# Four column blocks instead of three for the down product of a gated block on eight cores

## The diff under test

The middle block of 384 columns (7 pieces of 4 tiles, 768 KB each) is split into one of 256 columns (4 pieces of 7 tiles, 896 KB each) and one of 128 columns (2 pieces of 14 tiles, 896 KB each). The last block keeps its columns and cuts. The new third block adds up in PSUM bank 4. There is one more finish and one more store, and each finish but the first waits for the end of the one before it.

```diff
-DOWN_BLOCKS = ((0, 512, 4), (512, 384, 4), (896, 128, 14))
+DOWN_BLOCKS = ((0, 512, 4), (512, 256, 7), (768, 128, 14), (896, 128, 14))
...
-        DOWN_BANK = (6, 7, 2)
+        DOWN_BANK = (6, 7, 4, 2)
...
                 dve.wait_ge(piece_used, block_end[b] + 1)
+                if b:
+                    dve.wait_ge(out_ready, b)
                 link(V.tensor_tensor(scaled[:, 0:width], ps[:, DOWN_BANK[b], 0:width], down_scale[:, cols], ALU.mult))
                 V.tensor_tensor(x1[:, cols], scaled[:, 0:width], x1[:, cols], ALU.add).then_inc(out_ready, 1)
```

## What the kernel has to compute

```python
x = x + tanh(g_xattn[0]) * matmul(fake_quant(layernorm(x)), fake_quant(ctx_4096))
# ffn on y = layernorm(x), H = 1024, FF = 3584
hidden = silu(y @ (gate_t * gate_s[:, None]).T) * (y @ (up_t * up_s[:, None]).T)
out    = hidden @ (down_t * down_s[:, None]).T        # down_t: (1024, 3584) int32
x = x + tanh(g_ffn[0]) * out
```

## Baseline

| what | value |
|---|---|
| time, median of 3 runs | 158.12 us (157.73 to 159.07) |
| the profiled execution's own time | 157.55 us |
| its span, slowest core (all cores 153.8 to 155.8) | 155.8 us |
| TensorE matmul busy | 93.5 us (60%) |
| VectorE busy | 89.5 us (57%) |
| ScalarE busy | 78.7 us (51%) |
| DMA on the chain that ended last | 61% |
| moved, mean rate | 49.44 MB, 317 GB/s |

### Profiler output for the unedited kernel

The page is one execution under the profiler, slowest core; times in us unless marked ns, Lnnn a source line. Parts: engine busy times, 40 slices in busy tenths (PEclk is TensorE's granted clock), DMA queues, the critical chain, the costliest instruction groups (busy, mean ns, idle before and its releaser), DMA issues.

```text
span 155.8 us, 2001 instructions; the slowest of 8 cores (153.8 to 155.8 us)
## 1 busy us (share of the span) xinstructions
PE 93.5 (60%) x672; PEld 62.5 (40%) x672; DVE 89.5 (57%) x205; ACT 78.7 (51%) x112; POOL 4.8 (3%) x9
## 2 busy tenths in 40 slices
PE   0000399117999997566467547744755486746673
PEld 0000234005788886454355336533521132323352
DVE  0467899889689967446565386373654213422261
ACT  3039997528067856455554375354645324242360
POOL 1002007100000000000000000000000000000000
PEclk9999999975599999999999999999999999999999
DMA  3999999999999999999999999999999999999962
GB/s 110 262 263 326 315 334 351 324 343 343 339 337 362 320 343 343 339 349 334 328 347 347 337 351 332 301 311 345 337 356 343 330 367 349 333 327 306 317 226 69
DMA packets 8075, 49.44 MB, mean 317 GB/s; under 512 B 897, under 2 KB 1409, under 8 KB 3074
## 3 DMA queue, kind: packets, MB, share of 16 engines
q1 hardware_dynamic: 8066, 49.32, 94.8%
HBM read 48.79 MB, written 0.52 MB: 317 GB/s over the span
## 4 chain that ended last, share of the span: by engine, by line
DMA 61%; PE 15%; issue 11%; DVE 5%; ACT 5%; POOL 1%; POOLq 0%; DVEq 0%
DMA stage<-in_gate_up 32%; DMA stage<-in_down 29%; PE ps L271 6%; PE ps L244 6%; ACT w L315 3%; PE ps L254 1%; PE ps L292 1%; DVE x_row L534 1%; DVE stats L395 1%; ACT a_q L330 1%; ACT aT L335 1%; PE ps L233 1%; DVE w L440 1%; DVE scaled L482 0%; ACT y_parts L351 0%
## 5 line engine op out<-in xcount | busy, mean ns | idle before, releaser
L315 ACT CAST w<-stage 128x1024 f16<-128x1024 int32 (+6 forms) x48 | 44.8, 937 | 46.8 <-DMA stage<-in_gate_up 22.9
L271 PE MATMUL ps<-xT,w 128*128 128x256 f16 x448 | 54.5, 281 | 20.3 <-ACT w L315 19.3
L440 DVE CAST w<-stage 128x1024 f16<-128x1024 int32 (+6 forms) x48 | 29.8, 625 | 49.9 <-DMA stage<-in_gate_up 24.1
L271 PEld LDWEIGHTS ps<-xT,w 128*128 128x128 f16 x448 | 43.9, 101 | 30.8 <-ACT w L315 12.4
L292 PE MATMUL ps<-w,hid 128*128 128x512 f16 (+2 forms) x168 | 27.1, 309 | 14.7 <-ACT w L315 14.4
L292 PEld LDWEIGHTS ps<-w,hid 128*128 128x128 f16 x168 | 13.0, 98 | 28.9 <-ACT w L315 20.9
L367 ACT ACTIVATE silu<-gate,gs_eff 128x128 f32<-128x128 f32 x28 | 9.7, 393 | 8.2 <-DVE gate L453 8.1
L299 ACT ACTIVATE stage<-stage,x_row,der 128x1024 f32<-128x1024 f32 x8 | 9.5, 1231 | 4.4 <-DMA stage<-in_ctx 4.2
L233 PE MATMUL ps<-ident,a_q 128*128 128x128 f16 x8 | 1.0, 308 | 16.8 <-ACT a_q L330 16.8
L453 DVE TENSOR_REDUCE gate<-ps 128x256 f32<-128x512 f32 x14 | 9.6, 685 | 1.6 <-PE ps L271 1.6
L453 DVE TENSOR_REDUCE up<-ps 128x256 f32<-128x512 f32 x14 | 9.6, 684 | 0.9 <-PE ps L271 0.6
(11 more groups left out here) (61 smaller groups left out, 35.9 us busy)
## 6 DMA issues: line engine op xcount, KB each, us to landing
stage<-in_gate_up SPq DMA_DIRECT2D x28, 1024.0 KB, 24.3
stage<-in_down SPq DMA_DIRECT2D x7, 1024.0 KB, 26.9
stage<-in_down SPq DMA_DIRECT2D x7, 768.0 KB, 23.6
stage<-in_ctx SPq DMA_DIRECT2D x4, 1024.0 KB, 13.6
stage<-in_down SPq DMA_DIRECT2D x2, 448.0 KB, 19.9
x_row<-in_x SPq DMA_DIRECT2D x1, 543.0 KB, 5.2
stage<-in_down SPq DMA_DIRECT2D x1, 320.0 KB, 18.0
stage<-in_down SPq DMA_DIRECT2D x1, 256.0 KB, 16.4
```

What stands on the lines that cost most here:

```text
L271: mm = pe.matmul(ps[:, bank + a, j * 2 * P:(j + 1) * 2 * P], weights[:, a, k, :], xT[:, k, :, :].rearrange("p m c -> p (m c)"), start=(k = ...
L315: nc.scalar.copy(w16[:, p % RING, 0:half], stage[:, (p + CTX_SLOTS) % STAGE, 0:half]).then_inc(act_cast, 1)
L440: V.tensor_copy(w16[:, p % RING, half:words], stage[:, (p + CTX_SLOTS) % STAGE, half:words]).then_inc(dve_cast, 1)
```

## Expected

The prediction took the weight transfers as the bound (DMA engines 99% busy) and subtracted a load-rate gain and an earlier end: 158.1 - 0.35 - 0.4 = 157.4 us, range 156.6 to 158.4.

## On the chip

New time over old: 1.0040, so close to no change.

The changed kernel took 158.5 us (median of 21 runs, 158.05 to 160.59), the kernel before 158.09 us (21 runs, 157.43 to 161.1). The ratio is 1.0040, 95% interval 1.0022 to 1.0058, so it is slower by 0.6 us (0.35 to 0.9); the medians lie 0.4 us apart. I had forecast 157.4 us.

The account below looks back on a forecast made before the run.

Parts of the forecast that it names:

- The rate of the loads: Middle-column loads (5.5 MB): 896 KB pieces run at about 338 GB/s, halfway between 331 and 344, saving some 0.35 us.
- The finish between the last casts: At the end, VectorE's 128-wide finish steps take 0.29 us, not 0.55; its cast starts 0.5 us earlier, the end 0.4 us.
- ScalarE's half of the cast: In the last block's 320-wide cast, ScalarE's own half, done at 150.77 us, was to bind once VectorE started earlier.
- The narrow matmuls are free: On TensorE, added 128-column matmuls (28 in 1.72 us) fit under a piece's arrival of over 2 us, costing nothing.
- The strongest rival: Added store delays last small pieces, larger pieces hold casts and slots longer, no rate gain: about 158.7 us; no separate chance.

## Looking back

### Why the prediction was wrong

The change was slower by 0.6 us. Most of that is time outside the spans, the stretch of device time before the first and behind the last instruction of a core: device time less the longest core's span was 2.12 to 2.17 us (medians) in each of the seven kernels with four blocks, and 1.77 to 1.81 us in the four with three blocks; against the kernel before on the same chip the difference was 0.32 to 0.38 us. The prediction had no term for it. This is shown as a place, not as a mechanism, and the cause stays open. It isn't the number of input tensors (the changed kernel with one less had 2.16 us, the kernel before with one more 1.81), nor TensorE's program length (the kernel before padded to 1526 TensorE instructions had 1.77 and 1.80 us, the change shortened to 1501 had 2.15), nor the number of stores (three stores in the changed kernel: 2.12 us). Not tried were the number of loads and their semaphores (47 in place of 48), the sizes of the new pieces, the added PSUM bank, and VectorE's added finish with its wait.

Inside the spans gains and losses were close to each other: mean span 155.04 us before, 155.24 after; the longest 155.77 and 156.14.

- **The rate of the loads: wrong.** The prediction put 0.35 us on 896 KB pieces running between the rates of 1024 and 768 KB pieces. This is the term of the sum that failed: it measured nothing. From the last 1024 KB piece to the last 448 KB piece took 19.70 us before and 19.78 after; the window from 128 to 146 us showed 331 and 330 GB/s. The other nine traces agree: means of 19.5 to 19.8 us with 768 KB pieces, 19.5 to 20.0 with 896. Two stretches at different times had been read as two sizes; the lower rate stayed with the stretch when its pieces grew.
- **The finish between the last casts: right, where TensorE keeps up.** It was said that a 128-wide finish lets VectorE cast the next piece 0.5 us earlier and ends the kernel 0.4 us earlier. The cast began 0.45 us earlier (150.12 to 149.66, mean of the cores). From the last 448 KB piece to the last add took 4.56 to 4.61 us on the eight cores before and 4.15 to 4.20 on seven after, just the 0.4 us. The limit was then TensorE, which ran its last 42 matmuls in one go (2.52 us), and not ScalarE's half of the cast, as was said. The eighth core took 5.47 us, and so the mean gain was 0.28 us (last add at 152.96 and 152.68).
- **The narrow matmuls are free: wrong.** They didn't delay the loads (the last 448 KB piece landed at 148.37 and 148.34 us), but they were put at nothing and cost in two ways.

  First, the fetch. 111 more TensorE instructions brought a sixth fetch of 16 KB, and on five of eight cores it was still running when the last store began. Those cores needed 2.56 to 3.24 us from the last add to the end, the other three 2.05 to 2.12; the mean rose from 2.08 to 2.56 us. It is shown by more than this trace. Over the two kernels and the nine experiments (88 cores) the fetch met the store on 17, with 2.28 to 3.33 us; on the 71 others it was 1.97 to 2.34 us, but for one core of the kernel before with 2.49. With 70 more TensorE instructions in idle time, which moved the fetch ahead, all four blocks kept, all cores were at 2.00 to 2.16 us. In the kernel before with TensorE's program made as long by waits at its start it appeared too, on four cores (2.43 to 3.33 us); with the same number of waits placed in idle time the fetch missed the store, and the tails were 1.98 to 2.20 us. So it takes both, the sixth fetch and its meeting with the store.

  Second, TensorE has little slack left at the end: a 896 KB piece of the new third block holds 28 matmuls (1.74 us), and each 448 KB piece behind it 14. In the four kernels with three blocks the stretch from the last 448 KB piece to the last add was 4.5 to 4.7 us on all 32 cores. In the seven with four blocks it was 4.13 to 4.20 on 29 cores, 4.3 to 4.7 on 20, and 4.8 to 5.7 on seven. On 19 of the 20 the last 896 KB and the last 448 KB piece had landed within 2.6 us of each other (at least 2.65 us apart on the 29), and TensorE ended 0.6 to 1.1 us behind the last cast, in place of 0.5 to 0.6: there the 0.4 us were lost in part or whole. On the seven the granted clock was lower while TensorE did its last matmuls: half of full speed for 3.4 us on three of them, core 1 of the changed kernel among these, and 0.81 on four. Stretches at half speed stood in the traces of both kinds of kernel, but with three blocks none fell into the last pieces. Whether the change makes them more likely there isn't shown.

  In the traces a fetch is a packet of 16,384 bytes (6 of them where there had been 5). It took 0.9 to 1.9 us, and where it met the last store it put the last 8 rows 0.1 to 1.0 us behind the 120 others, against 0.06 to 0.07 us on the 71 cores where it didn't.
- **The strongest rival** was that the added store would take DMA time from the last pieces, for 158.7 us. The time came close, but by another way: the last 448 KB piece landed at 148.37 and 148.34 us, and joining the two middle stores in the changed kernel didn't help (ratio 1.008 to the kernel before).

Taking the fetch away doesn't win the change back: with it moved and one input less, the mean span was 0.35 us below the kernel before (156.95 and 157.30), and the ratio still 1.0033 (0.9997 to 1.0069), since 0.38 us outside remained and the longest span gained only 0.07 us. How much the spread of the longest core adds, the intervals don't resolve.

### What to carry to other kernels

Compare device time less the longest span first: what a change costs there (0.32 to 0.38 us here) shows in no view of the trace. Don't turn two stretches of one trace into a law of transfer size; see that the stretches differ in nothing else. Read such a gain core by core: a mean of 0.28 us was 0.4 us on seven cores and a loss on one, and the slowest core sets the time. And where more, smaller instructions replace fewer, look at where the instruction fetches fall, above all beside the last store (its last 8 rows came 0.1 to 1.0 us behind the others here), behind which no other work of the kernel stands, and ask whether the engine still keeps up when two pieces land close together.

### What the runs showed of the hardware that was not expected

- A 16 KB instruction fetch runs as one packet for 0.9 to 1.9 us. When the last store (128 rows of 512 bytes) began meanwhile, 8 of its rows, a sixteenth, came 0.1 to 1.0 us behind the rest.
- The same program's sixth fetch came at quite different times on its cores: in the changed kernel between 151.0 and 153.3 us on six cores, and after the span's end (156.5 and 156.7 us) on two.
- A wait on TensorE for a semaphore long set isn't free: 89 more instructions of two waits each delayed the first matmul from 26.2 to 36.1 us (means of the cores), 0.11 us for each.
- The change cost 0.32 to 0.38 us of device time outside the first and last instruction of the longest core (1.77 to 1.81 us there with three blocks, 2.12 to 2.17 with four).
- A stretch at half the granted clock (3.4 us, 146.3 to 149.7) fell into the last pieces of one core of the changed kernel and made its last add 1.3 us later than on the other seven, counted from the last 448 KB piece. TensorE had been idle for 1.91 us before it; on core 1 of the kernel before, 1.90 us of idle time at 139.9 us was followed by none.
